# Adding the two picked expert rows by accumulating transfers instead of VectorE sums

## What was changed

The gathered copies `yy`, their four loads and `picked_both` go. GpSimd issues four accumulating transfers from `picked` to `acc`: for pick 0 the tiles 0 to 3 and 4 to 7, then for pick 1 the same, each after pick 0 of its half has landed. They wait for all scatters, for the six gated sums (`s_fin3`) and for a copy of the residual into tiles 6 and 7 of `acc` (`s_z3`), which VectorE now makes ahead of the shared feed-forward's last part. The statistics of tiles 0 to 5 come after all products `h`, each half behind its second transfer.

```diff
-        yy = over("yy", [P, TILES, 2, HID], "wqup_lo")
@@ SyncE
-            for b in range(YB):
-                sp.wait_ge(s_sc[b], 16 * len(range(b, SLOT_TILES, YB)))
-            for i in range(TILES // 2):
-                load(yy[:, 2 * i:2 * i + 2],
-                     picked[4 * i * P:4 * (i + 1) * P].rearrange("(t p r) d -> p t r d", p=P, r=2), ld_y[i])
@@ GpSimd
                 from_slots(i)
+
+            for b in range(YB):
+                pool.wait_ge(s_sc[b], 16 * len(range(b, SLOT_TILES, YB)))
+            pool.wait_ge(s_z3, 1)
+            pool.wait_ge(s_fin3, 6)
+            for r in range(2):
+                for g in range(2):
+                    if r:
+                        pool.wait_ge(ld_y[g], 16)
+                    rows = picked[8 * g * P:8 * (g + 1) * P].rearrange("(t p r) d -> p t r d", p=P, r=2)[:, :, r]
+                    nc.gpsimd.dma_start(acc[:, 4 * g:4 * g + 4], rows, accum_op=ALU.add).then_inc(ld_y[2 * r + g], 16)
@@ VectorE
-            def picked_both(i):
-
-                ts = slice(2 * i, 2 * i + 2)
-                dve.wait_ge(ld_y[i], 16)
-                tt(acc[:, ts], yy[:, ts, 0], acc[:, ts] if i < 3 else x2x[:, ts, 0, 0:HID], ALU.add).then_inc(s_z3, 1)
-                dve.wait_ge(s_z3, 2 * i + 1)
-                tt(acc[:, ts], yy[:, ts, 1], acc[:, ts], ALU.add).then_inc(s_z3, 1)
-                dve.wait_ge(s_z3, 2 * i + 2)
-
+            nc.vector.tensor_copy(acc[:, 6:], x2x[:, 6:, 0, 0:HID]).then_inc(s_z3, 1)
             for j in range(BEFORE, 2 * SFT + 1):
                 h(j)
             dve.wait_ge(s_dn, 2 * SFT)
             for t in range(TPC, 6):
                 gated(t)
-            h(2 * SFT + 1)
-            for i in range(4):
-                picked_both(i)
-                if i == 1:
-                    stats(0)
-                h(2 * SFT + 2 + i)
-            for t in range(1, 6):
-                stats(t)
+            for j in range(2 * SFT + 1, NIT):
+                h(j)
+            for g in range(2):
+                dve.wait_ge(ld_y[2 + g], 16)
+                for t in range(4 * g, min(4 * g + 4, 6)):
+                    stats(t)
             dve.wait_ge(s_dn, NIT)
```

## The computation

```python
shared = sigmoid(x @ shared_gate_w.T) * (silu(g) * u @ shared_down_w.T)
top_w, top_i = top_k(softmax(x @ gate_w.T), 2)          # two picks of 8 experts
ye = expert(x)                                          # silu(x w1g) * (x w1u) @ w2, per expert
out = einsum('teh,te->th', ye, combine(top_w, top_i)) + shared
x = layernorm(x + out)
```

## The kernel as it stood

| | before |
|---|---|
| median of 3 runs | 276.62 us (275.01 to 276.81) |
| the profiled execution: its own time, its span | 276.0 us, 273.5 us |
| busy, share of the span: PE, VectorE, ScalarE, GpSimd | 86%, 64%, 60%, 62% |
| chain that ended last, by engine | PE 45%, VectorE 18%, GpSimd 15%, ScalarE 12%, DMA 3% |

### One profiled run, no edit

The page is one execution under the profiler, slowest core; times in us unless marked ns, Lnnn a source line. Parts: engine busy times, 40 slices in busy tenths (PEclk is TensorE's granted clock), DMA queues, the critical chain, the costliest instruction groups (busy, mean ns, idle before and its releaser), DMA issues.

```text
span 273.5 us, 6098 instructions
## 1 busy us (share of the span) xinstructions
PE 235.0 (86%) x1909; PEld 191.3 (70%) x1925; DVE 175.0 (64%) x408; ACT 165.1 (60%) x544; POOL 168.8 (62%) x187
## 2 busy tenths in 40 slices
PE   6999669797898878689965899999899999999950
PEld 2657456676677766578764687788699999998940
DVE  0357977849999797679688983687333333323781
ACT  2489875989788968688755433332355555552124
POOL 8384867787899697978966986570044444442044
PEclk9999999999999999999999999999999999999995
DMA  6980301208599976556059299323423433113704
GB/s 202 388 297 4 77 0 32 48 15 230 165 239 287 275 202 174 160 147 151 0 115 251 70 244 304 111 82 88 136 85 119 122 120 101 59 58 106 261 17 137
DMA packets 59438, 38.81 MB, mean 142 GB/s; under 512 B 35888, under 2 KB 55088, under 8 KB 59408
## 3 DMA queue, kind: packets, MB, share of 16 engines
q1 hardware_dynamic: 38928, 23.30, 29.8%
q10 hardware_dynamic: 18608, 9.89, 12.3%
q0 software_dynamic: 1872, 5.25, 5.4%
HBM read 18.05 MB, written 16.18 MB: 125 GB/s over the span
## 4 chain that ended last, share of the span: by engine, by line
PE 45%; DVE 18%; POOL 15%; ACT 12%; issue 6%; DMA 3%; ACTq 0%; SPq 0%; POOLq 0%; DVEq 0%
ACT junk L503 5%; PE ps_s L1031 5%; PE ps_p L1078 4%; PE ps_o L1078 3%; PE ps_q L1057 3%; PE ps_q L1058 3%; PE ps_q L1059 3%; PE ps_q L729 3%; ACT xT_sb L512 3%; DMA xT_sb<-xT_in 3%; PE ps_q L731 2%; PE ps_q L730 2%; DVE l_sb L1421 2%; POOL s_sb L1210 2%; POOL s_ex L1203 2%
## 5 line engine op out<-in xcount | busy, mean ns | idle before, releaser
L1261 POOL DMA_INDIRECT picked<-ye,xg x23 | 22.0, 958 | 42.8 <-ACT ye L668 42.5
L503 ACT ACTIVATE junk<-ps_q 128x128 f32<-128x128 f32 x128 | 33.8, 329 | 0.0
L503 ACT ACTIVATION_READ_ACCUMULATOR junk<-ps_q 128x1 f32 x128 | 31.9, 260 | 0.0
L1157 POOL TENSOR_TENSOR q_r<-q_r,nhalf 128x8 f32<-128x8 f32 x16 | 27.9, 1741 | 1.3
L1195 POOL TENSOR_TENSOR qs<-q_a,q_b 128x512 f32<-128x512 f32 x16 | 22.3, 1394 | 10.0 <-DVE q_b L1379 10.0
L492 ACT COPY qs<-ps_q 128x512 f32<-128x512 f32 x32 | 18.4, 593 | 12.5 <-PE ps_q L731 11.1
L1651 DVE TENSOR_TENSOR xg_lo<-ps_t,xg_hi 128x256 fp32r<-128x256 f32 x23 | 9.8, 424 | 24.4 <-ACT xg_hi L647 24.4
L1031 PE MATMUL ps_s<-sw_dn,s_sb 128*128 128x256 f32 (+1 forms) x96 | 24.3, 385 | 0.5 <-DVE s_sb L1640 0.3
L1210 POOL TENSOR_TENSOR s_sb<-s_ex,l_sb 128x512 f32<-128x512 f32 x16 | 18.4, 1149 | 9.4 <-DVE l_sb L1423 9.2
L1254 POOL DMA_INDIRECT slots<-x2x,row x16 | 17.5, 1096 | 9.4 <-DVE row L1518 5.5
L639 ACT ACTIVATE act_g<-ps_q 128x256 f32<-128x256 f32 (+3 forms) x18 | 8.2, 457 | 23.7 <-PE ps_q L731 23.7
(11 more groups left out here) (245 smaller groups left out, 719.4 us busy)
## 6 DMA issues: line engine op xcount, KB each, us to landing
slots<-pad ACTq DMA_DIRECT2D x8, 1024.0 KB, 4.9
vg<-vg_tok SPq DMA_DIRECT2D x32, 128.0 KB, 2.9
xg<-slots SPq DMA_DIRECT2D x23, 136.0 KB, 2.1
yy<-picked SPq DMA_DIRECT2D x4, 512.0 KB, 5.4
sw_raw<-wffn_in SPq DMA_DIRECT2D x6, 256.0 KB, 4.8
e_raw<-wffn_in SPq DMA_DIRECT2D x16, 88.0 KB
xT_sb<-xT_in SPq DMA_DIRECT2D x2, 512.0 KB, 5.7
w_raws<-w_qup_in SPq DMA_DIRECT2D x2, 512.0 KB, 8.2
```

Source lines behind the costliest of these rows:

```text
L503: nc.scalar.activation(junk[:, c % 2], ps_q[:, h * D:(h + 1) * D], ACT.Square, accum_out=q_ss[:, u % 2, h:h + 1]).then_inc(s_q_ss, 1)
L1157: return nc.gpsimd.tensor_tensor(dst, dst, nhalf[0:rows, 0:dst.shape[-1]], ALU.pow)
L1261: nc.gpsimd.indirect_dma_start(out=picked, out_offset=bass.IndirectOffsetOnAxis(ap=xg[:, i % XB, HID:HID + 1].bitcast(U32), axis=0), in_=y ...
```

## Measured

The edit cost 1.5% of the run time.

The changed kernel takes 280.36 us (median of 4 runs, 278.44 to 281.06) against 276.12 us in the runs of the kernel before beside it: ratio 1.0146, 95% interval 1.0082 to 1.0210. Its profiled execution took 280.01 us, with a span of 278.2 us (before: 276.0 and 273.5).

What follows compares the result with a forecast made beforehand. VectorE and GpSimd were taken to set the time near the end. Two transfers in series at 5.4 us, then two statistics of 1.1 us, start GpSimd 1.3 us later; this was said to give 278.2 us, range 275.5 to 283.

Steps and rivals of the forecast that it cites:

- That the sums held back the statistics: Near the end on VectorE: the last of eight sums ends at 262.2 us, so the second tile's statistics begin only at 262.66.
- the best case: Transfers at the shortest 3.9 us: both halves complete before 263, GpSimd's last pair at 267.6 instead of 268.38, giving 275.8 us.
- That the statistics would wait for two transfers in series: After the gated sums, about 252.7: two transfers per half at 5.4 us each, first half complete at 263.5, 1.3 us later.
- The price of 5.4 us: Each adding transfer was estimated to cost as much as plain loads of the same 512 KB: 3.9 to 6.8 us, median 5.4.
- Why in series: For each half of the tokens, the second pick's transfer may start only when the first has landed.
- The second half by one issue of 2 us behind: GpSimd's issue for 512 rows estimated at 2 us: second half complete at 265.5, ready before its pairs come.
- The terms as written: At the end: statistics take 1.1 us, GpSimd starts at 264.7 instead of 263.4, 1.3 us later; the tiles' copy is free.
- the tail upwards: Long tail above 278.2 us: 3 us more per adding transfer would be 6 us more at the end.

## Afterwards

### Why the time rose, and where the prediction was right and wrong

The main cause: the adding transfers move the 2 MB of picked rows at 166 to 198 GB/s, where plain transfers of the same rows run at 337 to 410 GB/s while the engines are full. They keep the DMA engines busy from 257 to 269 us, beyond VectorE's last product at 263.6 us, so the statistics, and all behind them, wait for them. With the adding alone taken out (the same four transfers from GpSimd, with the same waits) the kernel took 277.12 us, ratio 1.0031 (1.0005 to 1.0057), against 280.36 us and 1.0146 (1.0082 to 1.0210) with it. With the series of waits alone taken out (the second pick added onto a cleared tile of its own) it took 280.50 us, ratio 1.0150.

The second part of the cause is the later start: the first transfer goes out 0.6 us after the sixth gated sum, where the plain loads had gone out 2.0 us before it. With the first quarter of the rows let go after four gated sums, 2.2 us earlier, the kernel took 278.44 us, ratio 1.0080 (1.0055 to 1.0106).

A rule on the Trainium skill's page "Collectives: The Full Stack" (section "The bandwidth ceiling: the fold count and why AG ≠ RS ≠ AR") is near to this, though it is about rings of cores and not about a kernel's own transfers. It says that ReduceScatter is slower than AllGather not for the arithmetic but since "the add needs two source reads", which halves the rate, 32 against 62 GB/s. The traces here agree with the factor of about two: 192 GB/s with the adding against 371 without it, in the stretches in which the engines first run full. The second read itself appears in no row here, and GpSimd's queue counts the same 7.34 MB with the adding and without it, so why the rate is halved stays open.

The steps of the prediction:

- **That the sums held back the statistics, so that without them up to 0.8 us could be won.** The prediction let the statistics start where the last sum had ended, and gave the best case as 275.8 us, bound by the last tiles' statistics alone. This was wrong. The last product held them back, and it follows TensorE and ScalarE: it stands 9.56 us behind the gated sums, 9.62 with the sums in between. With plain transfers issued by SyncE, and the sums left out altogether, the kernel took 276.40 us, ratio 1.0020 (0.9994 to 1.0046), and GpSimd's last pair started 16.2 us after the gated sums, where 14.9 had been forecast for this case and 15.7 measured before. GpSimd's four pairs, one behind the other from the last product on, still set the end. The statistics of tile 0, which had been taken early at 257.8 us, now stand behind all products, which delays the first pair by 0.5 us (10.7 to 11.2 us after the gated sums). This last link is read from the traces, and was not run by itself.
- **That the statistics would wait for two transfers in series, at 5.4 us each, from the end of the gated sums.** The place was right, the sum too small. The first half was complete 12.9 us after the gated sums, not 10.8: 0.6 us until the first issue, 5.9 us, 0.3 us to the next issue, 6.1 us. Of the 2.1 us that were missing, 1.2 us are the price of an adding transfer, which was taken as that of a plain load, and 0.9 us are the two steps from a wait's end to the issue, which the sum left out. GpSimd's first pair came 3.5 us later than before, relative to the gated sums, where 1.3 us had been forecast. A last 0.3 us, also not in the sum, lies behind the last pair: from its start to the end of the span it is 5.4 us in all four kernels whose transfers GpSimd issued, and 5.1 us in the two where SyncE did. What causes it stays open.
- **The price of 5.4 us.** It came from four loads queued at once, and so probably held some waiting behind one another already; plain transfers in the place of the adding ones land after 4.1 to 4.3 us (medians). An adding one takes 6.0.
- **Why in series.** The prediction priced a latency that is paid twice. The runs showed a rate. When no transfer waited for another, they landed after 5.8 to 12.2 us instead, and the kernel was as slow.
- **The second half by one issue of 2 us behind.** An issue took 1.27 to 1.9 us, and the second half came 2.7 us behind (266.55 to 269.22), and delayed nothing: the last tiles' statistics ended at 272.6, GpSimd was free at 272.7. It was closer than forecast.
- **Time.** 278.2 us was forecast, 280.36 measured, inside the range of 275.5 to 283. The terms as written give 277.9 (276.62 and 1.3), not 278.2. The rise was 4.2 us where about 1.6 had been forecast, and the outcome, slower by over 1%, had got 0.42 against 0.54 for a time within 1%. That the time lies in the range is owed to the range's upper end: the tail upwards was put down to a dearer adding transfer, and that is what came, by 0.6 us on each landing against the 5.4 of the sum, 1.7 us over a plain one in the same place.

### What to carry to other kernels

An adding transfer saves a sum on a compute engine, and here paid for it with about twice the time on the DMA engines. From this I would expect it to pay, which no run here shows, where the engine is what the end waits for and the DMA has time to spare; here VectorE's sums had filled gaps between products, and the DMA work moved to where everything waits for it. When two transfers stand in series on the chain of waits, look at the rate in that stretch before taking the wait for the cause: here the engines were full at half the rate of plain transfers, and removing the wait gained nothing. And when a transfer adds onto a result, it can start only when the result is there, while a load into a copy of its own can go ahead: the 2.2 us of earlier issue for a quarter of the bytes gave 1.9 us back.

### What the runs showed of the hardware

- Adding into the on-chip tile ran at 166 to 198 GB/s in the stretches of 2 to 3 us shown above; plain transfers of the same rows ran at 337 GB/s (issued by SyncE, 2,112 packets) and 371 and 410 GB/s (issued by GpSimd, 576 packets). The packet count made little difference, the adding a factor of about two.
- GpSimd was busy for 1.27 to 1.9 us with issuing an adding transfer of 512 rows, and for 0.75 to 0.82 us with a plain one. The issuer of plain transfers hardly mattered for the landing: 4.3 us from GpSimd, 4.1 us from SyncE (medians).
